# Cross attention and routed experts on one core: the V product with V columns stationary, on four column groups, in half-batch bursts

**Trace summary.** One profiled execution on the slowest core, in us unless ns is written; L12 is line 12 of the kernel. 1 busy time (PEld: TensorE's weight loads), 2 busy tenths in 40 slices (PEclk: granted clock), 3 DMA queues, 4 the chain that ended last, 5 costly groups with the idle time before them and its releaser, 6 DMA issues.

```text
span 2700.8 us, 44779 instructions
## 1 busy us (share of the span) xinstructions
PE 2597.4 (96%) x14593; PEld 2315.3 (86%) x14593; DVE 1074.0 (40%) x2478; ACT 1056.1 (39%) x2035; POOL 592.1 (22%) x964
## 2 busy tenths in 40 slices
PE   5999999999993999999999999999999999999998
PEld 4999998999993889889889988988988898898897
DVE  4776776777762423312411421331241232123111
ACT  2554455455541433423423432342342343234222
POOL 2253444454534111111001111101100110110000
PEclk7998999999996999999999999999999999999999
DMA  9666565566542422411411421240142132123011
GB/s 215 211 175 168 167 179 156 170 175 176 168 122 64 137 47 75 102 23 33 123 39 32 110 65 27 70 107 17 30 127 44 32 102 72 28 67 94 6 16 20
DMA packets 208740, 255.77 MB, mean 95 GB/s; under 512 B 39664, under 2 KB 107024, under 8 KB 208528
## 3 DMA queue, kind: packets, MB, share of 16 engines
q1 hardware_dynamic: 186336, 211.06, 27.4%
q0 software_dynamic: 22192, 42.15, 8.7%
HBM read 176.41 MB, written 76.76 MB: 94 GB/s over the span
## 4 chain that ended last, share of the span: by engine, by line
PE 67%; DMA 0%; DVE 0%; ACT 0%; POOL 0%; SPq 0%; issue 0%; POOLq 0%; DVEq 0%; ACTq 0%
PE h_ps L63 11%; PE h_ps L65 11%; PE h_ps L64 11%; PE y_ps L65 11%; PE y_ps L64 11%; PE y_ps L63 11%; PE t_ps L1154 1%; DMA b_rows<-in_b 0%; POOL out_rows L1036 0%; POOLq L846 0%; ACT y_sb L1064 0%; DVE xT_lo L1097 0%; DVE w_lo L1103 0%; SPq L966 0%; SPq L968 0%
## 5 line engine op out<-in xcount | busy, mean ns | idle before, releaser
L1128 DVE TENSOR_TENSOR h_lo<-h,h_hi 128x384 fp32r<-128x384 f32 (+1 forms) x384 | 232.2, 605 | 1283.6 <-ACT h_hi L1081 1283.6
L1080 ACT ACTIVATE h<-h_ps,b1T 128x384 f32<-128x384 f32 (+1 forms) x384 | 237.0, 617 | 1169.6 <-PE h_ps L65 1169.6
L63 PE MATMUL h_ps<-xT_hi,w_lo 128*128 128x384 f32 (+1 forms) x1536 | 546.2, 356 | 2.6 <-DVE xT_lo L1097 1.5
L65 PE MATMUL h_ps<-xT_hi,w_hi 128*128 128x384 f32 (+1 forms) x1536 | 546.3, 356 | 0.0
L64 PE MATMUL h_ps<-xT_lo,w_hi 128*128 128x384 f32 (+1 forms) x1536 | 544.6, 355 | 0.0
L63 PE MATMUL y_ps<-w_hi,h_lo 128*128 128x512 f32 x1280 | 505.7, 395 | 0.0
L65 PE MATMUL y_ps<-w_hi,h_hi 128*128 128x512 f32 x1280 | 503.6, 393 | 0.0
L64 PE MATMUL y_ps<-w_lo,h_hi 128*128 128x512 f32 x1280 | 502.5, 393 | 0.0
L1036 POOL DMA_INDIRECT out_rows<-y_sb,give x80 | 132.8, 1660 | 882.3 <-ACT y_sb L1064 865.2
L63 PEld LDWEIGHTS h_ps<-xT_hi,w_lo 128*128 128x128 f32 x1536 | 289.4, 188 | 36.1 <-issue 5.1
L64 PEld LDWEIGHTS h_ps<-xT_lo,w_hi 128*128 128x128 f32 x1536 | 289.0, 188 | 30.8
(11 more groups left out here) (142 smaller groups left out, 3040.7 us busy)
## 6 DMA issues: line engine op xcount, KB each, us to landing
staged<-in_w SPq DMA_DIRECT2D x256, 256.0 KB, 2.8
ctx_sb<-in_ctx SPq DMA_DIRECT2D x16, 1024.0 KB, 7.1
x_sb<-in_x SPq DMA_DIRECT2D x16, 1024.0 KB
k_stack<-k_parts SPq DMA_DIRECT2D x64, 256.0 KB, 5.0
q_stack<-q_parts SPq DMA_DIRECT2D x64, 256.0 KB, 4.6
x_again<-in_x SPq DMA_DIRECT2D x64, 256.0 KB, 4.0
out_rows<-x SPq DMA_DIRECT2D x64, 256.0 KB, 2.5
xn_table<-xn SPq DMA_DIRECT2D x64, 256.0 KB, 2.2
```

The source lines that it names most:

```text
L63: nc.tensor.matmul(out, w_lo, x_hi, start=start, stop=False)
L65: return nc.tensor.matmul(out, w_hi, x_hi, start=False, stop=stop)
L1080: nc.scalar.activation(h[:, g % 2, 0:n], h_ps[:, g % 2, 0:n], ACT.Relu, bias=bias)
L1128: nc.vector.tensor_tensor(h_lo[:, g % 2, 0:n], h[:, g % 2, 0:n], h_hi[:, g % 2, 0:n].bitcast(F32), ALU.subtract).then_inc(h_lo_set, 1)
```

**Starting point.**

| | before |
|---|---|
| time, median of 3 | 2718.37 us (2704.39 to 2734.53) |
| profiled execution | span 2700.8 us |
| TensorE busy | 2597.4 us (96%) |
| VectorE busy | 1074.0 us (40%) |
| ScalarE busy | 1056.1 us (39%) |
| GpSimd busy | 592.1 us (22%) |
| V product, 2048 instructions of 128x32 | 261.1 us busy |

**Reference program.**

```python
x = x + jnp.tanh(g_xattn[0]) * _L0_xattn_ref(_layernorm(x, axis=-1), ctx_1024, mask_SxS2_bk0, ...)
x = x + jnp.tanh(g_ffn[0]) * _L0_ffn_ref(_layernorm(x, axis=-1), ...)   # 8 experts, top 2, capacity 1.25

# _L0_xattn_ref; x and ctx are (16, 512, 512), 16 query heads summed in groups of 4, 4 KV heads of 32
q_g = q.reshape(b, s, KVH, G, HD).sum(axis=3)
scores = jnp.einsum('bhsd,bhad->bhsa', q_g, k)
scores = jnp.where(mask[None, None, :, :], scores, -jnp.inf)
attn = jax.nn.softmax(scores / HD ** 0.5, axis=-1)
out = jnp.einsum('bhsa,bhad->bhsd', attn, v)
out = jnp.transpose(out, (0, 2, 1, 3)).reshape(b, s, KVH * HD)
return out @ Wo
```

**Change tried.** The order of units becomes head-major within half a batch: two blocks of queries for head 0, two for head 1, and so on; 8 units make a half. The turned probabilities of a whole half are kept in SBUF (and a second buffer for the other half), and ScalarE makes 11 of the 16 copies of a batch, VectorE 5. The V product of a half comes in one burst: the stationary operand is a head's 32 V columns, the moving one is that head's turned probabilities of two query blocks (256 columns), and the result is 32 partitions of PSUM, one column group per head. It comes out already turned, so the inverse row sums are spread over the 32 columns of a head, turned by TensorE, copied, and multiplied in. The steps behind it move to later slots, and some fall in the second batch after (`prev2`).

```diff
+HALVES = 2
+HQ = NT // HALVES
+HU = UNITS // HALVES
+DVE_TURNS = (1, 4, 7, 10, 13)
...
-        pT_sb = sb("pT_sb", [P, 2, S])
-        inv_sum = sb("inv_sum", [P, KVH])
-        o_sb = sb("o_sb", [P, P])
-        oT_hi, oT_lo = sb("oT_hi", [P, P], F32R), sb("oT_lo", [P, P], F32R)
+        pT_sb = sb("pT_sb", [P, HALVES, KVH, NT, HQ * P])
+        inv_wide = sb("inv_wide", [P, HQ, P])
+        invT = sb("invT", [P, HQ * P])
+        oT = sb("oT", [P, HQ * P])
+        oT_hi, oT_lo = sb("oT_hi", [P, HQ * P], F32R), sb("oT_lo", [P, HQ * P], F32R)
         x_again = sb("x_again", [P, 2, D])
         x2 = sb("x2", [P, 2, D])
...
+
+        logit_ps, invT_ps = y_ps[:, 0:E], y_ps[:, 0:HQ * P]
 
         passed = sem("passed")
...
+        def unit(u):
+            half, rest = divmod(u, HU)
+            h, i = divmod(rest, HQ)
+            return half * HQ + i, h, half, i
+
+
+        T_INV = [HU * half + HU + 1 for half in range(HALVES)]
+        T_WEIGH = [t + 1 for t in T_INV]
+        T_OT = [t + 1 for t in T_WEIGH]
+        T_Y = [T_OT[q // HQ] + 1 + 2 * (q % HQ) for q in range(NT)]
+        T_X2 = [t + 1 for t in T_Y]
+        T_LN2 = [t + 2 for t in T_Y]
+        T_XT = [t + 6 for t in T_Y]
+        T_LOGIT = [t + 7 for t in T_Y]
+        T_GATE = T_LOGIT[-1] + 1
+
...
-            emit(0, 0, True, False, True)
+            emit(-1, 1, False, False, False, True)
+            emit(0, 0, True, False, False, True)
+            emit(1, 1, True, True, False, True)
             with eng.Fori(0, (BATCHES - 4) // 2) as i:
-                emit(i * 2 + 1, 1, True, True, True)
-                emit(i * 2 + 2, 0, True, True, True)
-            emit(BATCHES - 3, 1, True, True, True)
-            emit(BATCHES - 2, 0, True, True, True)
-            emit(BATCHES - 1, 1, True, True, False)
-            emit(BATCHES, 0, False, True, False)
-
-        def due(slot, b, par, main, prev, n, first, every=1):
-
-
-            for at, bb, pp, live in ((slot, b, par, main), (slot + UNITS, b - 1, 1 - par, prev)):
-                k, rest = divmod(at - first, every)
-                if live and rest == 0 and 0 <= k < n:
-                    return k, bb, pp
...
+                    return slots.index(slot + back * UNITS), b - back, (par + back) % 2
             return None
+
+        def turned_by(u):
+
+            whole, part = u // UNITS, u % UNITS + 1
+            n_dve = sum(t < part for t in DVE_TURNS)
+            return whole, part - n_dve, n_dve
+
+        def await_turned(eng, b, u):
+
+            _, n_act, n_dve = turned_by(u)
+            since(eng, pT_act, b * (UNITS - len(DVE_TURNS)) + n_act)
+            since(eng, pT_dve, b * len(DVE_TURNS) + n_dve)
 
         def normalises(b, slot, slots=1):
...
+                        half, bb, _ = it
+                        act.wait_ge(oT_set, bb * HALVES + half + 1)
+                        since(act, y_made, bb * NT + half * HQ)
+                        nc.scalar.activation(oT_hi[:], oT[:], ACT.Copy).then_inc(oT_hi_set, 1)
+                    if it := due(s, b, par, lives, T_XT):
                         q, bb, pp = it
...
+                    if (it := due(s, b, par, lives, [u + 2 for u in range(UNITS)])) and it[0] not in DVE_TURNS:
                         u, bb, _ = it
+                        _, h, half, i = unit(u)
                         act.wait_ge(turned, bb * UNITS + u + 1)
-                        since(act, weighed, bb * UNITS + u - 1)
-                        nc.scalar.activation(pT_sb[:, 0], pT_ps[:, 0], ACT.Copy).then_inc(pT_even, 1)
-                    if it := due(s, b, par, main, prev, 1, 29):
+                        since(act, weighed, (bb - 1) * HALVES + half + 1)
+                        nc.scalar.activation(pT_sb[:, half, h, :, i * P:(i + 1) * P],
+                                             pT_ps[:, u % 2].rearrange("p (t r) -> p t r", t=NT), ACT.Copy)\
+                            .then_inc(pT_act, 1)
+                    if it := due(s, b, par, lives, [T_GATE + 2]):
...
                 nc.vector.bn_aggr(mean_var[:, t], stats[:, t]).then_inc(aggr_set, 1)
 
-            def emit(b, par, main, prev, nxt):
+            def emit(b, par, main, prev, prev2, nxt):
                 n = b + 1
+                lives = main, prev, prev2
                 for s in range(UNITS):
-                    if it := due(s, b, par, main, prev, NT, 7, 4):
-                        q, bb, _ = it
-                        m = bb * NT + q
-                        dve.wait_ge(weighed, bb * UNITS + 4 * q + 4)
-                        dve.wait_ge(inv_set, m + 1)
-                        since(dve, oT_made, m)
-                        nc.vector.tensor_tensor(
-                            o_sb[:].rearrange("p (h e) -> p h e", h=KVH),
-                            o_ps.rearrange("p (h e) -> p h e", h=KVH),
-                            inv_sum[:].unsqueeze(2).to_broadcast([P, KVH, HD]), ALU.mult).then_inc(o_set, 1)
+                    if it := due(s, b, par, lives, T_OT):
+                        half, bb, _ = it
+                        k = bb * HALVES + half
+                        dve.wait_ge(weighed, k + 1)
+                        dve.wait_ge(invT_set, k + 1)
+                        since(dve, oT_hi_set, k)
+                        nc.vector.tensor_tensor(oT[:], o_bank[:, half], invT[:], ALU.mult).then_inc(oT_set, 1)
                     if isinstance(b, int) and b < 0 and s in PREPARE_AT:
                         prepare(PREPARE_AT[s])
                     if main:
 
-                        q, h = divmod(s, KVH)
+                        q, h, _, _ = unit(s)
                         since(dve, scored, b * UNITS + s + 1, passed)
                         since(dve, turned, b * UNITS + s - 3, passed)
                         nc.vector.tensor_tensor_reduce(probs[:, s % 4], score_ps[:, s % 2], mask_bias[:, q], -SCALE,
...
                             nc.vector.tensor_tensor(lo, bank, hi.bitcast(F32), ALU.subtract).then_inc(a_lo, 1)
-                    if it := due(s, b, par, main, prev, NT, 8, 4):
-                        q, bb, _ = it
-                        dve.wait_ge(oT_hi_set, bb * NT + q + 1)
-                        nc.vector.tensor_tensor(oT_lo[:], oT_ps, oT_hi[:].bitcast(F32), ALU.subtract)\
+                    if it := due(s, b, par, lives, T_OT):
+                        half, bb, _ = it
+                        dve.wait_ge(oT_hi_set, bb * HALVES + half + 1)
+                        since(dve, y_made, bb * NT + half * HQ)
+                        nc.vector.tensor_tensor(oT_lo[:], oT[:], oT_hi[:].bitcast(F32), ALU.subtract)\
                             .then_inc(oT_lo_set, 1)
-                    if it := due(s, b, par, main, prev, NT, 10, 4):
+                    if it := due(s, b, par, lives, T_X2):
                         q, bb, _ = it
                         m = bb * NT + q
...
+                    if (it := due(s, b, par, lives, [u + 2 for u in range(UNITS)])) and it[0] in DVE_TURNS:
                         u, bb, _ = it
+                        _, h, half, i = unit(u)
                         dve.wait_ge(turned, bb * UNITS + u + 1)
-                        since(dve, weighed, bb * UNITS + u - 1)
-                        nc.vector.tensor_copy(pT_sb[:, 1], pT_ps[:, 1]).then_inc(pT_odd, 1)
-                    if it := due(s, b, par, main, prev, NT, 11, 4):
+                        since(dve, weighed, (bb - 1) * HALVES + half + 1)
+                        nc.vector.tensor_copy(pT_sb[:, half, h, :, i * P:(i + 1) * P],
...
-                    if it := due(s, b, par, main, prev, UNITS, 2):
+                    if it := due(s, b, par, lives, [u + 2 for u in range(UNITS)]):
                         u, bb, _ = it
                         pe.wait_ge(exped, bb * UNITS + u + 1)
-
-                        since(pe, pT_odd if u % 2 else pT_even, bb * (UNITS // 2) + u // 2)
+                        if u >= 2:
+                            await_turned(pe, bb, u - 2)
+                        else:
+                            await_turned(pe, bb - 1, UNITS + u - 2)
                         for t in range(NT):
                             last = turn(pT_ps[:, u % 2, t * P:(t + 1) * P], probs[:, u % 4, t * P:(t + 1) * P])
                         last.then_inc(turned, 1)
-                    if it := due(s, b, par, main, prev, NT, 8, 4):
+                    if it := due(s, b, par, lives, T_Y):
                         q, bb, _ = it
                         m = bb * NT + q
-                        pe.wait_ge(o_set, m + 1)
+                        pe.wait_ge(oT_hi_set, bb * HALVES + q // HQ + 1)
+                        pe.wait_ge(oT_lo_set, bb * HALVES + q // HQ + 1)
                         since(pe, x2_set, m)
                         since(pe, logits_set, m - 1)
-                        turn(oT_ps, o_sb[:]).then_inc(oT_made, 1)
-                    if it := due(s, b, par, main, prev, NT, 14, 4):
+                        w = slice(q % HQ * P, (q % HQ + 1) * P)
```

(139 more changed lines are left out.)

15 lines of the change are left out of this document (7 added, 8 removed).

**Outcome.** New time over old: 1.0266, so slower.

The changed kernel took 2789.31 us (median; 2787.63 to 2792.03), against 2721.36 us for the kernel before in the same session: a ratio of 1.0266, 95% interval 1.0228 to 1.0304. It is slower by 2.7%.

The account below looks back on a forecast made before the run. The prediction took TensorE's work per batch to bound the attention stage. 136 us saved, less 32 for waits and 4 for the tail, made 100 us gained: 2,618 us, range 2,565 to 2,705.

Parts of the forecast that it names:

- The V product's price: Attention stage: V product 4.5 us per batch on four overlapping column groups, against 13.0; TensorE relieved of 8.5, 136 over 16.
- The premise that TensorE's work per batch sets the rate, and only that counts: Attention stage: TensorE, busy 197.40 of 200 us, is the bound, at about 49 us per batch.
- What comes back: Attention stage: TensorE waits for VectorE and bursts wait for copies, 2 us per batch, 32 us in all.
- full slots: Attention stage: VectorE's order is fixed, so slots with much to do make TensorE wait; part of the 2 us per batch.
- the burst's wait for the last copy: Attention stage: the V product's burst cannot start before the last copy; part of the 2 us per batch.
- some small work: VectorE, attention stage: unpriced work named beside three lost copies of 0.68 us per batch; its load stays near 35 us.
- The tail: End of the attention stage: three slots more cost 4 us.
- The way to a slower kernel: V product: column groups do not overlap in float32, 14.7 us instead of 13.0; with burst waits near 2,750 us; slower: 0.08.

**Why the prediction was wrong.**

**The main cause.** The kernel was to take 2,618 us after the change and took 2789.31, against 2721.36 before. By the profiles of the attention stage, the change took 9.7 us of work per batch off TensorE (46.0 to 36.2), but TensorE then stood idle for 9.8 us per batch instead of 1.2, waiting for VectorE, and worked at half clock so long that this cost 6.9 us instead of 0.6. That is 14.9 us lost against 9.7 gained, 5.2 us per batch, 83 us over the attention stage (the two profiles are 87 us apart, the medians 68, so up to 1.2 us of the 14.9 belongs to the quick profiled execution of the kernel before). Two small changes of order and a narrow reciprocal in place of the wide one, with the V product left on its four column groups, turned a kernel 2.7% slower than before into one 1.2% faster (2695.73 us; interval 0.9% to 1.4%). So it is the slot plan and VectorE's wide reciprocal that cost, not the new form of the product.

**The V product's price: right.** The prediction had 8.5 us per batch less work for TensorE, if four column groups run side by side. All of TensorE's work fell by 9.7. A burst of 32 instructions with 256 columns each took 1.87 us at full clock, 3.7 us per batch against 13.0 for the old form and 14.7 for groups one after another as the prediction reckoned them. A 512-column instruction on rounded data takes 0.23 us, so even at that rate 32 times 256 columns one after another would be 3.7 us per burst. The groups overlap in float32 as well, by a factor of at least two. The Trainium skill ("TensorE: Matmul & The Clock Gate", "Measured speedup vs the span model") gives 2.38 times for three column groups of 512 columns; the direction agrees, and the factor for four in float32 no run here isolates.

**The premise that TensorE's work per batch sets the rate, and only that counts: wrong.** It rested on TensorE being busy for 197 of 200 us. That says what bounds the kernel now, not how far the next bound is. The kernel before with three quarters of its V matmuls left out, an estimated 9.8 us per batch and 156 us in all off TensorE, took 2652.58 us, only 75 us less, and TensorE began to wait for VectorE's `oT_lo`, the rest part of the attention output (30.6 us of 400). The V instructions of each slot had covered delays of VectorE.

**What comes back: the term that failed, 2 us per batch in the prediction, 14.9 measured** (8.6 of idle time, 6.3 of half clock). The prediction named two causes for its 2 us, full slots and the burst's wait for the last copy. The burst waited 0.7 us in 400; the full slots were the right cause at far too low a price. Three edits, with gains of 62, 45 and 45 us alone and 101 us together, show two places of the loss, and a fourth run shows the clock:

- *Steps in the slot of their producer.* The router product of query block q shares the PSUM tile `y_ps` with the y product (the output weights' product) of block q + 1, and so waits until VectorE has made that block's residual sum x2 out of it. Before, it stood one slot behind that sum; now, for blocks 1 and 3, counted from 0 (slots 21 and 29), it stands in the same slot: 27.9 us of waiting in 400. Making x2 a slot earlier gave 62 us. The ranks had moved behind a preparation step of their own slot in the ring of two banks: one slot later gave 45 us. At the ranks TensorE had waited 18.4 us in 400 for `cT_lo`, which VectorE makes in that same slot. Both moves could be read from the diff; the prediction named "slots with much to do" and did not look at them one by one.
- *The wide reciprocal.* The prediction called it "some small work" and saw VectorE relieved by three copies, 2.0 us per batch. A reciprocal of 128x256 takes 1.74 us, twice per batch 3.5 us, so the relief was eaten. VectorE's load as such hardly changed, from 34.8 to 35.6 us per batch, near the 35 predicted; what cost was a long operation ahead of one that TensorE waits for. With the inverse taken of 8 columns and copied out (0.19 and 0.29 us) the changed kernel gained 45 us, for 40 us less work of VectorE. The old kernel's reciprocal worked on 128x4 and took 0.17 us.
- *The clock.* After a wait of 2.58 us TensorE was granted 0.50 for the next 5 us and more; the second V burst, behind waits of 1.60 and 2.81 us, took 3.52 us instead of 1.87. The prediction had no term for it. With 50 idle products per batch put into the waits, about 5.8 us more work by the 512-column rate (7.0 by the busy time), the clock rose from 0.84 to 0.98 and the kernel became 46 us faster. The Trainium skill ("TensorE: Matmul & The Clock Gate", "HAM oscillation — how this bites in real kernels") describes that waits between bursts of products throw the clock back to half again and again; the rows agree, with waits for VectorE in the place of its waits for DMA, and with waits shorter than those of its example.

**The tail: right.** Three slots more at the end were put at 4 us; the way from the last score to the experts' first product grew by 3.8 us.

**The way to a slower kernel: not the one that came.** The prediction gave 0.08 to a slower kernel and named serial column groups, with some waits, as the strongest way to it, near 2,750 us. The groups overlapped; waits and the half clock made the kernel slower all the same.

What stays open: the three edits together explain 101 us of the 238 that the term makes over 16 batches (14.9 each). With them TensorE still idles 5.7 us per batch and loses 4.8 to the half clock. It waits mostly before scores, behind VectorE's slot 14: masking, x2, statistics and the picking of experts take VectorE 4.4 us there, and TensorE needs 1.4 for its own part. That this slot is the cause was read from the timeline only; no run moved it. No run has two of the three edits without the third, so which of them overlap is not known either.

**What to carry to other kernels.**

An engine that is busy for 98% of a stretch may have the next bound a few per cent behind it: before crediting a saving in full, leave the work out once and see what comes back; here half did. When work is gathered from every slot into bursts, check each step of the new plan for a producer in its own slot, since the small work spread over the slots had been hiding those delays. A wait of TensorE between busy stretches is to be priced with the half clock that can follow: 6.9 us on 9.8 of idle time in the changed kernel, 4.8 on 5.7 with the three edits, but only 1.6 on 5.8 in the kernel before with a quarter of its V product.

**What the runs showed of the hardware that was not expected.**

- VectorE's reciprocal costs by the element far more than a copy: 1,743 ns for 128x256 against 294 ns for a copy of the same shape out of 8 columns; on 128x8 the reciprocal took 193 ns.
- TensorE's clock fell from its upper to its lower level after a single idle time of 2.58 us behind a full stretch. It was granted half for 5 us of work behind it. More work, put into the gaps, gave a shorter run (2748 us against about 2,794).
- Products in different column groups of 32 columns overlapped in float32: 32 instructions of 256 columns took 1.87 us, 58 ns apart. At the rate of the rounded 512-column products (0.23 us) 256 columns would take 115 ns each.
